# Output projection of attention from hi and lo parts instead of plain fp32 operands

### Which function is being tuned?

```python
q, k, v = x @ Wq, x @ Wk, x @ Wv          # 16 / 4 / 4 heads of 128
...
scores = einsum('bhqd,bhkd->bhqk', q, k) * scale + causal
out = einsum('bhqk,bhkd->bhqd', softmax(scores), v)
return out.transpose(0, 2, 1, 3).reshape(B, S, 16 * 128) @ Wo    # [256, 2048] @ [2048, 256]
```

### Which lines change?

The attention output of a unit is written twice: ScalarE copies it out of PSUM as the hi part, and VectorE then subtracts that from PSUM for the lo part, at the start of its next unit, ahead of the maxima. TensorE waits for the lo part, both ahead of the output projection and ahead of the next product with V. The projection is now three products. Wo goes through the raw buffers like the other weights, as four more pieces; ScalarE makes their hi parts in units 0, 1, 3 and 4 of the first batch, VectorE the lo parts of two and GpSimd those of two. The room for it comes from an unused stretch of SBUF.

```diff
-SPLITS = 6
+SPLITS = 10
...
-            wo = at(scope, "wo", [P, HEADS, HID], F32)
+            wo = at(scope, "wo", [P, 2, HEADS, HID], F32R)
...
-            oT = at(scope, "oT", [P, 2, SEQ], F32)
-            spare = at(scope, "spare", [P, 1024 + 1536 + 4096 + 512], F32)
+            oT = at(scope, "oT", [P, 2, 2, SEQ], F32R)
+            spare = at(scope, "spare", [P, 1024 + 1536], F32)
...
-        splits = [piece_of(wk, wk_v, all_k), q4[0], q4[1], piece_of(wv, wv_v, all_k), q4[2], q4[3]]
+        o4 = [(wo_v[:, 4 * r:4 * r + 4, :], wo[:, :, 4 * r:4 * r + 4, :], 4) for r in range(4)]
+        splits = [piece_of(wk, wk_v, all_k), q4[0], q4[1], piece_of(wv, wv_v, all_k), q4[2], o4[0], q4[3], o4[1], o4[2], o4[3]]
...
-        BY_POOL = tuple([1] + list(range(SHARED_AT, EXPERTS_AT)) + [EXPERTS_AT + 1, EXPERTS_AT + 2])
+        BY_POOL = tuple([1, 5, 9] + list(range(SHARED_AT, EXPERTS_AT)) + [EXPERTS_AT + 1, EXPERTS_AT + 2])
...
-            for r in range(4):
-                sp.dma_start(wo[:, 4 * r:4 * r + 4, :], wo_v[:, 4 * r:4 * r + 4, :]).then_inc(in_wo[r], 16)
...  (times_v)
-                    pe.wait_ge(o_hi, u)
+                    pe.wait_ge(o_lo, u)
...  (project_out)
-                pe.wait_ge(o_hi, u + 1)
+                pe.wait_ge(o_lo, u + 1)
...
-                    pe.wait_ge(in_wo[p // 2], 16)
+                    wait_split(pe, O_SPLIT[p // 2])
                 for j in range(2):
                     for t in range(NT):
-                        mm = nc.tensor.matmul(y_ps[:, t, :], oT[:, j, t * P:(t + 1) * P], wo[:, 2 * p + j, :],
-                                              start=(p == 0 and j == 0 and t == 0), stop=(p == UNITS - 1 and j == 1), skip_group_check=True)
+                        for n, (os, ws) in enumerate(PASSES):
+                            mm = nc.tensor.matmul(y_ps[:, t, :], oT[:, os, j, t * P:(t + 1) * P], wo[:, ws, 2 * p + j, :],
+                                                  start=(p == 0 and j == 0 and t == 0 and n == 0),
+                                                  stop=(p == UNITS - 1 and j == 1 and n == 2), skip_group_check=True)
...  (ScalarE, o_split)
-                nc.scalar.activation(oT[:, :, :], o_ps[:, :, :], ACT.Copy).then_inc(o_hi, 1)
+                nc.scalar.activation(oT[:, 0], o_ps[:, :, :], ACT.Copy).then_inc(o_hi, 1)
...  (ScalarE, unit p)
                     if first and p == 1:
-                        split_hi(5)
+                        split_hi(6)
+                    if first and p in (0, 1, 3, 4):
+                        split_hi({0: 5, 1: 7, 3: 8, 4: 9}[p])
...  (VectorE)
+            def o_rest(b, p):
+                u = UNITS * b + p
+                dve.wait_ge(o_hi, u + 1)
+                nc.vector.tensor_tensor(oT[:, 1], o_ps[:, :, :], oT[:, 0].bitcast(F32), ALU.subtract).then_inc(o_lo, 1)
...  (VectorE, first in unit p, ahead of the maxima)
+                    if p > 0:
+                        o_rest(b, p - 1)
+                    elif not first:
+                        o_rest(b - 1, UNITS - 1)
...
-                    if first and p < 2:
-                        split_lo((4, 5)[p])
+                    if first and p < 4:
+                        split_lo((4, 6, 7, 8)[p])
...  (VectorE, after the last batch)
             act_rest(0)
+            o_rest(b, UNITS - 1)
             product(1)
...  (GpSimd, unit p)
+                    if first and p == 5:
+                        split_lo(9)
...
+                    if first and p == 0:
+                        split_lo(5)
```

More of the change, by code:

```diff
@@ L220, in build @@
         raw_in = [sem(f"raw_in{i}") for i in range(RAW)]
-        in_wo = [sem(f"in_wo{i}") for i in range(4)]
         c_step, mod_cols, cols_out, gates_step, diag_ok, mod_rows, rows_out = (sem(n) for n in (
@@ L231, in build @@
         s_ok, max_ok, exp_ok, rsum_ok, norm_ok = (sem(n) for n in ("s_ok", "max_ok", "exp_ok", "rsum_ok", "norm_ok"))
-        pT_ok, pT_hi, pT_lo, o_ok, o_hi = (sem(n) for n in ("pT_ok", "pT_hi", "pT_lo", "o_ok", "o_hi"))
+        pT_ok, pT_hi, pT_lo, o_ok, o_hi, o_lo = (sem(n) for n in ("pT_ok", "pT_hi", "pT_lo", "o_ok", "o_hi", "o_lo"))
         d_ok, y_read, x1_ok = (sem(n) for n in ("d_ok", "y_read", "x1_ok"))
@@ L264, in build @@
         all_k = slice(0, KV * HD)
-        splits = [piece_of(wk, wk_v, all_k), q4[0], q4[1], piece_of(wv, wv_v, all_k), q4[2], q4[3]]
+        o4 = [(wo_v[:, 4 * r:4 * r + 4, :], wo[:, :, 4 * r:4 * r + 4, :], 4) for r in range(4)]
+        splits = [piece_of(wk, wk_v, all_k), q4[0], q4[1], piece_of(wv, wv_v, all_k), q4[2], o4[0], q4[3], o4[1], o4[2], o4[3]]
         K_SPLIT, V_SPLIT = 0, 3
-        Q_SPLIT = [1, 2, 4, 5]
+        Q_SPLIT = [1, 2, 4, 6]
+        O_SPLIT = [5, 7, 8, 9]
         SHARED_AT = SPLITS
```

### What does the profiler show before the change?

The page is one execution under the profiler, slowest core; times in us unless marked ns, Lnnn a source line. Parts: engine busy times, 40 slices in busy tenths (PEclk is TensorE's granted clock), DMA queues, the critical chain, the costliest instruction groups (busy, mean ns, idle before and its releaser), DMA issues.

```text
span 489.5 us, 9231 instructions
## 1 busy us (share of the span) xinstructions
PE 412.2 (84%) x2603; PEld 367.9 (75%) x2603; DVE 318.1 (65%) x1046; ACT 278.0 (57%) x777; POOL 306.0 (63%) x260
## 2 busy tenths in 40 slices
PE   3698799999997898997989898985688999999700
PEld 3597698899886787876878687774577899999600
DVE  4637675467766778577695765676788766666325
ACT  3346758767676575756657744633577656555400
POOL 1484677668573599864799646476055677777713
PEclk9889999999999999999999999997999999999955
DMA  8910089999930001000001222224689778788574
GB/s 258 372 50 0 2 271 344 339 339 339 331 126 1 0 25 46 25 1 1 24 24 48 64 74 95 71 90 163 169 212 240 115 128 134 128 130 128 67 213 146
DMA packets 55449, 65.31 MB, mean 133 GB/s; under 512 B 3561, under 2 KB 48745, under 8 KB 55401
## 3 DMA queue, kind: packets, MB, share of 16 engines
q1 hardware_dynamic: 47096, 54.04, 36.2%
q0 software_dynamic: 8304, 10.69, 13.5%
HBM read 29.09 MB, written 35.62 MB: 132 GB/s over the span
## 4 chain that ended last, share of the span: by engine, by line
PE 45%; DVE 17%; ACT 11%; issue 9%; POOL 9%; DMA 6%; SPq 2%; POOLq 0%; ACTq 0%; DVEq 0%
PE bank L628 8%; PE bank L532 6%; PE bank L652 5%; PE bank L456 5%; POOL x_rows L1663 3%; PE bank L490 3%; PE bank L501 2%; ACT work L911 2%; PE bank L515 2%; PE bank L475 2%; PE bank L595 2%; DMA causal<-causal_dram 2%; POOL work L1642 2%; PE bank L640 2%; DVE bank L1186 2%
## 5 line engine op out<-in xcount | busy, mean ns | idle before, releaser
L1677 POOL DMA_INDIRECT sums<-out_of,ids x47 | 73.1, 1556 | 35.8 <-ACT out_of L1057 25.6
L1642 POOL TENSOR_TENSOR work<-work,rsum 128x768 f32<-128x768 f32 x32 | 47.1, 1473 | 67.2 <-DVE rsum L1195 67.1
L628 PE MATMUL bank<-w_all,xT 128*128 x282 | 58.5, 344 | 6.3 <-DVE xT L1389 5.7
L532 PE MATMUL bank<-wo,oT 128*128 128x256 f32 x256 | 60.8, 380 | 0.0
L456 PE MATMUL bank<-hT,wq 128*128 128x256 f32 x384 | 55.4, 296 | 0.0
L628 PEld LDWEIGHTS bank<-w_all,xT 128*128 128x128 f32 x282 | 45.7, 194 | 8.7 <-issue 8.6
L456 PEld LDWEIGHTS bank<-hT,wq 128*128 128x128 f32 x384 | 50.5, 199 | 1.0 <-issue 0.7
L532 PEld LDWEIGHTS bank<-wo,oT 128*128 128x128 f32 x256 | 46.6, 190 | 5.5
L652 PE MATMUL bank<-w_all,aT 88*128 x282 | 45.2, 296 | 0.0
L1620 POOL TENSOR_TENSOR work<-work,sinT 128x512 f32<-128x512 f32 x32 | 44.0, 1374 | 0.0
L595 PE MATMUL bank<-hT,sgu 128*128 128x512 f32 x132 | 36.4, 421 | 8.4 <-ACT on_act L1024 8.4
(11 more groups left out here) (197 smaller groups left out, 1004.7 us busy)
## 6 DMA issues: line engine op xcount, KB each, us to landing
x_rows<-blank SPq DMA_DIRECT2D x4, 4968.0 KB, 36.7
x_of_tile<-x_rows SPq DMA_DIRECT2D x47, 138.0 KB, 2.5
raw<-gate_up_dram SPq DMA_DIRECT2D x10, 512.0 KB
sums<-blank SPq DMA_DIRECT2D x3, 1152.0 KB, 8.0
summed<-sums SPq DMA_DIRECT2D x12, 256.0 KB, 5.3
raw<-down_dram SPq DMA_DIRECT2D x8, 352.0 KB
raw<-wq_dram SPq DMA_DIRECT2D x4, 512.0 KB
wo<-wo_dram SPq DMA_DIRECT2D x4, 512.0 KB, 9.7
```

The costliest lines, as they stand in the source:

```text
L532: mm = nc.tensor.matmul(y_ps[:, t, :], oT[:, j, t * P:(t + 1) * P], wo[:, 2 * p + j, :], start=(p == 0 and j == 0 and t == 0), stop=(p == ...
L628: mm = nc.tensor.matmul(gu_ps[t % 2], xT[:, t % 2, xsel, kc, :], w_gu[:, e, ws, kc, :, :].rearrange("p e g n -> p (e g) n"), start=(k == 0 ...
L1642: nc.gpsimd.tensor_tensor(e, e, by, ALU.mult).then_inc(norm_ok, 1)
L1677: nc.gpsimd.indirect_dma_start(sums_d[t % SUMS][:, :], bass.IndirectOffsetOnAxis(ids[:, t % IDS:t % IDS + 1], 0), out_of[:, t % 4, :], Non ...
```

### How long did it take before?

| | |
|---|---|
| Median of three runs | 491.38 us |
| The profiled execution's own time | 491.28 us |
| Its span in the trace | 489.5 us, granted clock 0.955 |
| TensorE busy | 412.2 us (84%) |
| TensorE weight loads busy | 367.9 us (75%) |
| VectorE busy | 318.1 us (65%) |
| ScalarE busy | 278.0 us (57%) |
| GpSimd busy | 306.0 us (63%) |
| Output projection, matmuls (L532) | 256 records, 60.8 us busy |
| Chain that ended last | TensorE 45%, VectorE 17%, ScalarE 11%, GpSimd 9% |

### Did it help?

Change in run time: +3.9%.

The changed kernel takes 510.33 us, the median of four runs (507.87 to 512.21). The kernel before, run beside it, takes 490.53 us (487.94 to 491.41). The ratio is 1.0393, with a 95% interval of 1.0348 to 1.0438: slower by 3.9%, some 19 us, where 492.5 us was predicted.

A forecast was written before the change was run, and what follows sets the result against it. The prediction took TensorE to bound the first batch, and in later batches TensorE in four units of eight, VectorE and GpSimd leading the others. Its terms, -2.4 + 1.2 + 2.4 = +1.2 us, gave 492.5 us, range 485.5 to 498.5.

The forecast's parts named there:

- What the products save (-2.4 us in the first batch): Output projection on TensorE, first batch: 1.43 us in place of 1.73, so 0.30 us less per unit, 2.4 us over eight.
- What the splitting costs (+1.2 us): Splitting Wo by four ScalarE copies and four subtractions: 1.2 us lost around the first two units, with room later.
- What the subtraction costs in the later batches (+2.4 us): Three later batches: per batch four units at +0.4 us and four TensorE-bound at -0.2 us, +0.8 us a batch.
- That the subtraction costs nothing in the first batch: First batch: TensorE was taken as the bound, and the sum held no term for VectorE's new subtraction there.
- That it costs time because it stands ahead of the maxima: Later batches, units VectorE and GpSimd lead: the 0.69 us subtraction, put ahead of the row maxima, lands on that path.
- The strongest way to the other side: TensorE bounds nearly all 32 units, the subtraction fits VectorE's waits: 9.6 us saved, about 483 us; faster by over 1%: 0.22.

### Why was the prediction wrong?

The main cause of the loss is the new subtraction in VectorE's queue, 0.69 us in each of 32 units. With the splitting of Wo and the three products kept, but the lo part of the attention output left out, the kernel took 495.69 us, 1.4% over before; with it, 510.33 us, 3.9% over. So 2.6%, some 12.5 us of about 19, belong to the lo part, its work on VectorE and TensorE's wait for it. That it is the work and not TensorE's wait for it was shown by subtractions at the same place whose result nobody used: TensorE's idle time ahead of the projection was then down from 18.3 to some 2.6 us, and the kernel took 512.54 us with 29.4 us of such work and 521.92 us with 38.2 us. TensorE waited further on instead, for what came later in VectorE's queue (15.9 and 17.9 us ahead of the product with V, where it was 5.1). The measure of delay used below is the start of VectorE's first row maximum of a unit in the trace, each kernel's first unit taken as its start, against the kernel before. Over the kernel without a lo part, that of the last unit came 13.4 us late for the 22.0 us of the changed kernel's subtraction, and 16.9 and 25.1 us late for 29.4 and 38.2 us of the unused ones.

Step by step:

- **What the products save (-2.4 us in the first batch): the duration right, the effect wrong.** A unit's projection takes 1.44 us in place of 1.73. But the three products beside the splitting, without a lo part, gave 1.0137 of the time of before, against 1.0132 with the splitting alone, though TensorE had 9.9 us less of projection to do, and the delay at the last unit was only 0.8 us smaller. The attention loop runs at the pace of several engines in turn; that another path stood close behind TensorE where it led is the likely reason, and no run shows which. In the changed kernel three of the 32 projections saved nothing at all: they took 2.8 to 2.9 us at a granted clock of 0.50, two of them right behind waits of 2.7 and 2.9 us for the lo part. The Trainium skill, "Perfetto Trace Analysis", section "Identifying the Most-Contended Engine", says to optimize the engine of highest occupancy first, and to judge TensorE's headroom by the busy share of its weight loads, among others, and not of its matmuls. TensorE was that engine before by either (weight loads 75%, matmuls 84%, VectorE 65%), and 9.9 us less work on it returned about 1 us in the medians: the measurement decides.
- **What the splitting costs (+1.2 us): mis-sized.** Four copies and four subtractions were to cost 1.2 us, at the first two units alone. The splitting alone cost 1.3% of the time, 6.5 us by a ratio whose interval is wide (0.6 to 2.0%), and 3.4 us of delay at the last unit. The step that failed is that I took undisturbed durations and saw room behind the second unit. GpSimd's split of Wo took 2.3 us, and a VectorE instruction of 0.17 us lasted 2.26 us beside it, just ahead of the maxima. With that split cut to 2 of 256 columns it was 0.17 us again, and the maxima came 2.1 us earlier. VectorE's own first split of Wo took 2.3 us and not 1.27, in the third unit, where I had seen room; with the splitting alone the delay grew by 2.8 us behind it, the largest single step. It was right that such work hurts in the first batch alone.
- **What the subtraction costs in the later batches (+2.4 us): mis-sized, and the main error.** I took four units in eight at +0.4 us, the instruction's 0.69 less the 0.3 us that TensorE saves, and let the others give back 0.2 us each. From unit 2 of the second batch to the last unit, 16 of 21 steps from unit to unit lost time. Thirteen of them lost 0.54 to 0.63 us, and the subtraction moves what stands behind it by 0.62 us: in a unit that VectorE leads, a cheaper projection doesn't shorten the path, so nothing is to be taken off. The other three lost 0.93 to 1.24 us. Five steps gave back 2.9 us. Net it was +8.1 us, over three times the forecast.
- **That the subtraction costs nothing in the first batch: wrong.** I had called TensorE the bound there. In the kernel before it is, from about 59 us on; in the changed kernel it is from unit 6 on only, at 86.7 us (the next four units gave back 1.3 us, as forecast). Up to unit 6 the chain of waits there runs through VectorE and ScalarE, which have gates, splits and constants to make. At unit 6 the maxima were 9.18 us late, and 4.1 us late without the lo part: about 5 us that the sum lacked.
- **That it costs time because it stands ahead of the maxima: not so.** With the subtraction one place later in VectorE's queue, behind them, the kernel took 507.84 us, 3.3% over before, and was as late at the last unit (16.2 and 16.0 us). The place only decides which engine waits.

The terms that were meant to cancel were thus a gain that the time doesn't show and two costs of some 6.5 and 12.5 us. The strongest way to the other side that I named, 483 us with the subtraction hidden in VectorE's waits, is the opposite of what happened: VectorE's 35% of idle time is waiting inside the loop, where added work doesn't fit in for free.

What stays open: how the splitting's 6.5 us divide (the trace accounts for 3.4 us of it before the last unit, and the kernel before took from 486.3 to 494.4 us in its runs), and what the slower clock of three projections cost in time. It isn't the main cause: with the subtraction halved and unused no projection ran at that clock, and the kernel took 512.54 us. The unused subtractions read SBUF alone and lasted longer beside GpSimd than the one they stand for; one from PSUM for which nobody waits was not run.

### What carries over to other kernels?

In a loop that hands each unit through four engines, an idle share says little: price an added instruction at its whole length in each unit where its engine is on the path, and a saved one at nothing until the trace shows that no other path stands close behind. Before trading TensorE's time for VectorE's, take the new instruction out and leave the rest; here that one run took 495.69 us against 510.33. Price a subtraction with both inputs in SBUF by rows in which GpSimd runs beside it, not by its shortest row (here 0.68 us, with a mean of 1.20).

### What did the runs show of the hardware?

VectorE's subtraction of 128x512 elements took 677 to 692 ns in all 32 units when one of its inputs was in PSUM, though GpSimd was at work beside it in 24 of them. The same shape with both inputs in SBUF took 677 ns at the least, 854 in the median and 3885 at the most, and on 128x256 elements 411, 588 and 3618 ns. The line in the changed kernel:

```profile
L1210 DVE TENSOR_TENSOR oT<-bank,oT x32: 677/691/692, 48.6 to 304.3; 128x512 fp32r<-128x512 f32 x32
```

With both inputs in SBUF, the eight that had no GpSimd instruction beside them took 678 to 692 ns. Eighteen of the 32 took longer, and each of these began while a GpSimd instruction ran and ended 0.55 or 0.56 us behind the end of one; with half the columns it was also 18, and 0.28 or 0.29 us. The longest, 3885 ns, lasted until 0.56 us behind the third GpSimd instruction in a row. Two rows of the kernel with the full unused subtraction:

```profile
220.71 1.27 POOL L1634 TENSOR_TENSOR work<-work,sinT 128x512 f32<-128x512 f32 x1
220.80 1.72 DVE L1211 TENSOR_TENSOR oT<-oT 128x512 fp32r<-128x512 f32 x1
```

This reads as VectorE standing still until GpSimd's instruction ends. Beside GpSimd's instructions lie also the gate instruction of 2.26 us (two SBUF inputs, ended with GpSimd's split; 0.17 us without it) and VectorE's split of Wo of 2.2 to 2.3 us. The Trainium skill, page "SBUF — State Buffer", section "Who interferes with whom", has the rule: an instruction of VectorE with at most one SBUF input does not contend with GpSimd (outside modes that use both port pairs), and one with two SBUF inputs contends with a GpSimd instruction that reads SBUF. By that rule the subtraction from PSUM is safe and VectorE's splits are not; this case's traces agree, with the numbers above.
